# Summing |w2| with eight ones matmuls on TensorE instead of three halvings on GpSimd, with the steps ordered anew

## What was changed

`w2_halve` and its three semaphores go. `alpha_out` waits for `w2_abs_done` and runs one accumulating matmul for each of the eight blocks. Its diff names the loop variable `m`; `MT` is 8.

```diff
-            def w2_halve(n, p):
-                pool.wait_ge(w2_abs_done, 1)
-                for k in range(3):
-                    if k:
-                        pool.wait_ge(w2_halved[k - 1], 1)
-                    m = MT >> (k + 1)
-                    pool.tensor_tensor(w2_abs[:, 0:m, :], w2_abs[:, 0:m, :], w2_abs[:, m:2 * m, :], ALU.add)\
-                        .then_inc(w2_halved[k], 1)
...
             def alpha_out(n, p):
                 pe.wait_ge(zeros_ready, 1)
-                pe.wait_ge(w2_halved[2], 1)
+                pe.wait_ge(w2_abs_done, 1)
                 pe.wait_ge(xh_ready, B)
                 pe.wait_ge(xnT_ready, B)
-                mm(back_ps[:, 0:HID], [(ones_sq[:, :], w2_abs[:, 0, :])])\
+                mm(back_ps[:, 0:HID], [(ones_sq[:, :], w2_abs[:, m, :]) for m in range(MT)])\
                     .then_inc(alpha2_sum, 1)
```

The lists of all four engines are also put in another order. Their first parts, where the order differs most (ScalarE, GpSimd, VectorE, TensorE):

```diff
+            do(wx0_high_part, ROW0)
+            do(wx2_high_part, ROW0)
             do(x_high, ROW0)
             do(x_out, ROW0)
-            do(wx2_high_part, ROW0)
+            do(sign_in, ROW0)
             do(xpw_tanhs, ROW0)
             do(xp_tanhs, ROW0)
-            do(sign_in, ROW0)
-            do(wx0_high_part, ROW0)
+            do(gelu, ROW0, 0)
+            do(sign_out, ROW0)
+            do(gelu, ROW0, 1)
+            do(w_tanh, ROW0)
+            do(decay, ROW0)
             do(abs_out, ROW0)
+            do(r_out, ROW0)
+            do(x_high, ROW1)
             do(x_out, ROW1)
-            do(x_high, ROW1)
-            do(sign_out, ROW0)
-            do(w_tanh, ROW0)
-            do(gelu, ROW0, 0)
-            do(gelu, ROW0, 1)
-            do(decay, ROW0)
-            do(r_out, ROW0)
             do(k_out, ROW0)
...
             do(split_wx2, ROW0)
+            do(clear_rx, ROW0)
+            do(wx0_low_part, ROW0)
             do(ln_power, ROW1)
-            do(wx0_low_part, ROW0)
             do(mix_sum, ROW0, 0)
-            do(w2_halve, ROW0)
-            do(clear_rx, ROW0)
+            do(h_low, ROW0, 0)
+            do(h_low, ROW0, 1)
             do(mix_sum, ROW0, 1)
...
             do(split_wx0, ROW0)
+            do(ln_stats_step, ROW1)
             do(x_low, ROW0)
-            do(ln_stats_step, ROW1)
+            do(alpha_in, ROW0)
             do(ln_apply, ROW1)
             do(split_xpw, ROW0)
             do(shift, ROW0)
             do(split_xp, ROW0)
+            do(place_ww2, ROW0)
             do(mix, ROW0, 0)
-            do(place_ww2, ROW0)
-            do(alpha_in, ROW0)
-            do(centre_wv, ROW0)
             do(mix, ROW0, 1)
+            do(masks_in, ROW0)
             do(mix, ROW0, 2)
             do(mix, ROW0, 3)
+            do(mix, ROW0, 4)
+            do(centre_wv, ROW0)
+            do(take, ROW0)
             do(shift, ROW1)
...
             do(mix_rank, ROW0)
+            do(ffn1, ROW0, 0)
+            do(mus, ROW0, 0)
             do(x_transpose, ROW1)
-            do(mus, ROW0, 0)
-            do(ffn1, ROW0, 0)
+            do(ffn1, ROW0, 1)
+            do(mus, ROW0, 1)
             do(w_rank, ROW0)
+            do(mus, ROW0, 2)
             do(w_proj, ROW0)
-            do(mus, ROW0, 1)
-            do(ffn1, ROW0, 1)
-            do(mus, ROW0, 2)
+            do(ffn2, ROW0, 0)
+            do(ffn2, ROW0, 1)
             do(mus, ROW0, 3)
             do(r_proj, ROW0)
             do(mus, ROW0, 4)
-            do(ffn2, ROW0, 0)
+            do(ffn1, ROW0, 2)
             do(k_proj, ROW0)
-            do(ffn1, ROW0, 2)
             do(alpha_out, ROW0)
             do(v_proj, ROW0, 0)
-            do(ffn2, ROW0, 1)
+            do(ffn1, ROW0, 3)
             do(v_proj, ROW0, 1)
```

More of the change, by code:

```diff
@@ L205, in rwkv6_gated_ffn @@
         alpha1_sum = sem("alpha1_sum")
-        w2_halved = [sem(f"w2_halved{k}") for k in range(3)]
         alpha2_sum = sem("alpha2_sum")
@@ L558, in spread @@
                 last.then_inc(sx_ready[j], 1)
+            do(wx0_high_part, ROW0)
+            do(wx2_high_part, ROW0)
             do(x_high, ROW0)
             do(x_out, ROW0)
-            do(wx2_high_part, ROW0)
+            do(sign_in, ROW0)
             do(xpw_tanhs, ROW0)
             do(xp_tanhs, ROW0)
-            do(sign_in, ROW0)
-            do(wx0_high_part, ROW0)
+            do(gelu, ROW0, 0)
[3 more added lines that the diff above has]
+            do(decay, ROW0)
             do(abs_out, ROW0)
+            do(r_out, ROW0)
+            do(x_high, ROW1)
             do(x_out, ROW1)
-            do(x_high, ROW1)
-            do(sign_out, ROW0)
-            do(w_tanh, ROW0)
-            do(gelu, ROW0, 0)
-            do(gelu, ROW0, 1)
-            do(decay, ROW0)
-            do(r_out, ROW0)
             do(k_out, ROW0)
             do(gelu, ROW0, 2)
+            do(expand, ROW0, 0)
             do(v_out, ROW0, 0)
-            do(expand, ROW0, 0)
+            do(gelu, ROW0, 3)
+            do(y0_high, ROW1)
             do(v_out, ROW0, 1)
-            do(y0_high, ROW1)
             do(expand, ROW0, 1)
-            do(g_tanh, ROW0, 0)
-            do(gelu, ROW0, 3)
-            do(expand, ROW0, 2)
+            do(gelu, ROW0, 4)
             do(xpw_tanhs, ROW1)
             do(xp_tanhs, ROW1)
-            do(gelu, ROW0, 4)
-            do(g_tanh, ROW0, 1)
+            do(expand, ROW0, 2)
+            do(g_tanh, ROW0, 0)
             do(expand, ROW0, 3)
@@ L593, in _ @@
             do(gelu, ROW0, 6)
+            do(g_tanh, ROW0, 1)
+            do(gelu, ROW0, 7)
             do(expand, ROW0, 5)
-            do(gelu, ROW0, 7)
+            do(gelu, ROW1, 0)
             do(w_tanh, ROW1)
@@ L598, in _ @@
             do(decay, ROW1)
+            do(r_out, ROW1)
             do(spread, ROW0, 1)
[L600 to L603, removed]
             do(gelu, ROW1, 1)
             do(k_out, ROW1)
+            do(o_square, ROW0, 0)
+            do(o_square, ROW0, 1)
             do(gelu, ROW1, 2)
             do(expand, ROW1, 0)
+            do(expand, ROW1, 1)
             do(gelu, ROW1, 3)
-            do(expand, ROW1, 1)
+            do(expand, ROW1, 2)
             do(gelu, ROW1, 4)
-            do(expand, ROW1, 2)
             do(v_out, ROW1, 0)
             do(expand, ROW1, 3)
+            do(gelu, ROW1, 5)
+            do(expand, ROW1, 4)
             do(v_out, ROW1, 1)
-            do(expand, ROW1, 4)
-            do(gelu, ROW1, 5)
             do(expand, ROW1, 5)
             do(gelu, ROW1, 6)
+            do(o_affine, ROW0, 0)
             do(kt_out, ROW1)
             do(gelu, ROW1, 7)
+            do(o_affine, ROW0, 1)
+            do(g_tanh, ROW1, 0)
+            do(spread, ROW1, 1)
             do(z_tanh, ROW0)
-            do(spread, ROW1, 1)
-            do(o_affine, ROW0, 0)
-            do(o_affine, ROW0, 1)
             do(o_square, ROW1, 0)
             do(o_square, ROW1, 1)
-            do(g_tanh, ROW1, 0)
             do(g_tanh, ROW1, 1)
@@ L733, in _ @@
             do(split_wx2, ROW0)
+            do(clear_rx, ROW0)
+            do(wx0_low_part, ROW0)
             do(ln_power, ROW1)
-            do(wx0_low_part, ROW0)
             do(mix_sum, ROW0, 0)
-            do(w2_halve, ROW0)
-            do(clear_rx, ROW0)
+            do(h_low, ROW0, 0)
+            do(h_low, ROW0, 1)
             do(mix_sum, ROW0, 1)
-            do(h_low, ROW0, 0)
             do(mix_sum, ROW0, 2)
             do(mix_sum, ROW0, 3)
-            do(h_low, ROW0, 1)
+            do(mix_sum, ROW0, 4)
             do(h_low, ROW0, 2)
-            do(mix_sum, ROW0, 4)
             do(diagonal_in, ROW0)
+            do(k_step, ROW0, 0)
             do(h_low, ROW0, 3)
-            do(k_step, ROW0, 0)
+            do(h_low, ROW0, 4)
             do(k_step, ROW0, 1)
-            do(h_low, ROW0, 4)
             do(k_step, ROW0, 2)
@@ L753, in _ @@
             do(k_step, ROW0, 3)
+            do(h_low, ROW0, 6)
             do(mix_sum, ROW1, 0)
+            do(h_low, ROW0, 7)
             do(k_step, ROW0, 4)
             do(k_step, ROW0, 5)
-            do(h_low, ROW0, 6)
-            do(h_low, ROW0, 7)
+            do(h_low, ROW1, 0)
             do(mix_sum, ROW1, 1)
@@ L761, in _ @@
             do(mix_sum, ROW1, 3)
-            do(h_low, ROW1, 0)
+            do(h_low, ROW1, 1)
             do(o_power, ROW0, 0)
-            do(h_low, ROW1, 1)
             do(o_power, ROW0, 1)
@@ L768, in _ @@
             do(k_step, ROW1, 0)
-            do(z_bias, ROW0)
+            do(h_low, ROW1, 3)
             do(k_step, ROW1, 1)
-            do(h_low, ROW1, 3)
+            do(mix_sum, ROW1, 4)
+            do(k_step, ROW1, 2)
             do(h_low, ROW1, 4)
-            do(k_step, ROW1, 2)
             do(k_step, ROW1, 3)
@@ L777, in _ @@
             do(k_step, ROW1, 5)
-            do(mix_sum, ROW1, 4)
+            do(z_bias, ROW0)
             do(h_low, ROW1, 6)
@@ L1108, in _ @@
             do(split_xp, ROW0)
+            do(place_ww2, ROW0)
             do(mix, ROW0, 0)
-            do(place_ww2, ROW0)
-            do(alpha_in, ROW0)
```

(91 more changed lines are left out.)

## The computation

```python
xn = layernorm(x)
# attention: five data-dependent token mixes, a decay w, r, k, v, g, then a scan
xp  = tanh((xn + delta * mu0) @ W_x0.T)               # delta = shifted xn - xn
mus = einsum(xp, W_x2) + x_bias                       # mu_r, mu_w, mu_k, mu_v, mu_g
r, k, v, g = ((xn + delta * mu_i) @ W_i.T for i in "rkvg")
w   = -exp(tanh((xn + delta * mu_w) @ W_w1.T) @ W_w2.T + b_w2)
s   = (groupnorm(rwkv6_scan(r, k, v, w, bonus)) * silu(g)) @ W_o.T
# feed-forward: weights replaced by sign(w) * mean(|w|) over each row
h   = gelu(xn @ (alpha1 * sign(w1)).T + b1)
out = x + s * silu(h @ (alpha2 * sign(w2)).T + b2)    # alpha2[d] = mean_h |w2[d, h]|, 1024 values
```

## The kernel as it stood

| what | value |
|---|---|
| profiled execution, its own time | 140.7 us |
| span of its slowest core (core 2) | 138.8 us; the others 134.1 to 138.4 |
| busy: PE, DVE, ACT, POOL | 114.7 us (83%), 98.6 (71%), 86.9 (63%), 78.1 (56%) |
| chain that ended last, by engine | PE 64%, DVE 21%, issue 5%, DMA 4%, ACT 3%, POOL 1% |
| the three halvings on POOL | 28.77 to 33.3 us, x3, 4.4 us busy |
| |w2| on ACT (L547) | 1.93 us at 25.48 |
| `low_s` load: issued, then landing | 3.75 us, 9.2 us later |
| `w1_rows` load (into `vf`) | 8.57 us, 12.6 us later |
| `w2_cols` load (into `gate`) | 9.05 us, 15.0 us later |

### One profiled run, no edit

How to read it: one execution, slowest core, us unless ns; L and a number is a source line. 1 busy time by engine, 2 the same in 40 slices (tenths; PEclk the granted TensorE clock), 3 DMA queues, 4 the chain that set the end, 5 groups by cost and what they waited for, 6 DMA issues and landing times.

```text
span 138.8 us, 2917 instructions; the slowest of 8 cores (134.1 to 138.8 us)
## 1 busy us (share of the span) xinstructions
PE 114.7 (83%) x1125; PEld 69.1 (50%) x1125; DVE 98.6 (71%) x166; ACT 86.9 (63%) x138; POOL 78.1 (56%) x65
## 2 busy tenths in 40 slices
PE   3943997239569999998967999997999789999980
PEld 2412334015034677453643575755776555896560
DVE  0369945999778447598896879459368454979892
ACT  3006308998551598898964679649997958740800
POOL 4020630599399363554790896994989469039300
PEclk9998569985677999999997799999999999999999
DMA  2997999622000000001210000000000000000044
GB/s 47 262 274 238 335 336 300 175 50 52 17 0 5 0 0 0 0 7 47 57 43 9 2 5 0 5 0 0 0 5 0 0 7 5 0 0 0 5 154 151
DMA packets 7806, 8.99 MB, mean 65 GB/s; under 512 B 2288, under 2 KB 7024, under 8 KB 7408
## 3 DMA queue, kind: packets, MB, share of 16 engines
q1 hardware_dynamic: 7792, 8.80, 21.3%
HBM read 6.70 MB, written 1.05 MB: 56 GB/s over the span
## 4 chain that ended last, share of the span: by engine, by line
PE 64%; DVE 21%; issue 5%; DMA 4%; ACT 3%; POOL 1%; DVEq 0%; ACTq 0%; POOLq 0%
PE proj_ps L1203 18%; PE front_ps L1203 15%; PE back_ps L1203 12%; PE hid_ps L1203 9%; PE ffn_ps L1203 8%; DVE yy L859 5%; DMA xt<-in_x 4%; DVE PT L951 2%; DVE ww_z L1057 2%; DVE RK L965 2%; DVE alpha L1089 2%; PE front_ps L1457 1%; DVE wv_mean L1068 1%; DVE stats L792 1%; DVE xn L808 1%
## 5 line engine op out<-in xcount | busy, mean ns | idle before, releaser
L325 POOL TENSOR_TENSOR yy<-yy,xnT 128x1024 f32<-128x1024 f32 x10 | 22.7, 2276 | 3.3 <-DVE yy L859 3.3
L665 POOL TENSOR_TENSOR hl<-hf,hh 128x512 f16<-128x512 f32 x16 | 18.8, 1183 | 6.4 <-ACT hf L400 6.4
L419 ACT ACTIVATE Rx<-RK 32x256 f32<-32x256 f32 x48 | 20.2, 420 | 2.0 <-DVE RK L965 1.4
L400 ACT ACTIVATE hh<-hid_ps,b_s,alpha 128x512 f16<-128x512 f32 x16 | 12.5, 779 | 7.1 <-PE hid_ps L1203 5.3
L1203 PE MATMUL proj_ps<-yy,wp_f 128*128 128x512 f32 x32 | 16.6, 646 | 0.0
L859 DVE SCALAR_TENSOR_TENSOR yy<-front_ps,xb_s,delta 128x512 f32<-128x512 f32 x20 | 14.1, 744 | 3.1 <-PE front_ps L1203 3.1
L951 DVE COPY_PREDICATED PT<-masks_s,back_ps 128x512 f32<-128x512 uint8 x12 | 10.9, 906 | 5.9 <-PE back_ps L1203 4.4
L1203 PE MATMUL ffn_ps<-sign,hh 128*128 128x256 f16 x64 | 14.8, 273 | 0.0
L1203 PE MATMUL ffn_ps<-sign,hl 128*128 128x256 f16 x64 | 14.7, 272 | 0.0
L1203 PE MATMUL hid_ps<-xh,sign 128*128 128x512 f16 x32 | 13.0, 406 | 1.8 <-ACT sign L531 1.1
L656 POOL TENSOR_TENSOR RK<-RK,D 128x256 f32<-128x256 f32 x10 | 7.0, 697 | 11.1 <-PE back_ps L1203 11.1
(11 more groups left out here) (135 smaller groups left out, 239.1 us busy)
## 6 DMA issues: line engine op xcount, KB each, us to landing
xt<-in_x SPq DMA_DIRECT2D x2, 512.0 KB, 6.0
Rx<-in_w_cols SPq DMA_DIRECT2D x1, 1024.0 KB, 10.8
vf<-in_w_rows SPq DMA_DIRECT2D x1, 1024.0 KB, 12.6
gate<-in_w_cols SPq DMA_DIRECT2D x1, 1024.0 KB, 15.0
out_y<-xt SPq DMA_DIRECT2D x4, 256.0 KB, 2.1
yy<-in_wx SPq DMA_DIRECT2D x1, 640.0 KB, 8.1
xps<-xph SPq DMA_DIRECT2D x16, 32.0 KB, 1.9
xps<-xpl SPq DMA_DIRECT2D x16, 32.0 KB, 1.8
```

The costliest lines, as they stand in the source:

```text
L325: eng.tensor_tensor(mixed, mixed, xnT[:, p, :, 1:T + 1], ALU.add).then_inc(y_ready[o], 1)
L400: last = act.activation(dst[:, m % 2, :], hid_ps[:, :], ACT.Gelu, bias=b1_s[:, m:m + 1], scale=alpha1[:, m:m + 1])
L419: last = act.activation(dst, src, ACT.Copy)
L665: pool.tensor_tensor(hl[:, m % 2, :], hf[:, m % 2, :], hh[:, m % 2, :], ALU.subtract)\
```

## Timing with the edit

The edit saved 3.4% of the run time.

| | us |
|---|---|
| before | 140.56 (median of 10 runs, 139.71 to 141.08) |
| after | 135.9 (median of 11 runs, 134.76 to 137.09) |
| ratio | 0.9659, 95% interval 0.9629 to 0.969: faster |

The kernel became 4.7 us faster; 139.9 us was forecast, with 137.4 as the lower end of the range. Executions in which the cores of one die had a clearly lower granted clock over their whole span (0.80 to 0.87) are left out of every ratio.

What follows compares the result with a forecast made beforehand. VectorE's work between the first two mixes bounds steps up to about 40 us, then TensorE; +3.0 ones matmuls, -1.7 r projection, -1.7 ffn2 make -0.4, later order another -0.3: 139.9 us, range 137.4 to 142.6.

Steps and rivals of the forecast that it cites:

- Removing the halvings gives nothing, seven more ones matmuls cost 3.0 us: GpSimd's halvings end at 33.3 us, far before the ones matmul at 47.33; seven more matmuls add 3.0 us on TensorE.
- ScalarE's new order makes xh late: ScalarE splits wx2 before writing xh, so xh is there at 15.4 us; rank matmuls began at 13.83; 1.5 us lost.
- The first mix near 29 us, the second near 32: VectorE's |w1| reduction delays the first mix to about 29 us; the second starts near 32 instead of 35.70, nothing between.
- The r projection near 38.3 instead of 40.03, 1.7 us gained: TensorE's r projection starts earlier because the second mix does; 1.7 us gained, with the loss from late xh already included.
- Two ffn2 blocks go into TensorE's hole, 1.7 us: TensorE's hole of 4.2 us takes ffn2 for two blocks, 0.87 us each by the chain, gaining 1.7 us.
- the granted clock of 0.66 from 30 to 40 us: TensorE was 5.80 us busy of these ten; the clock was read as a mean between two levels, with no term.
- -0.3 us for the order behind the front: Later exchanges of levels and feed-forward steps were put at another -0.3 us, an estimate with a wide margin.
- the stall near 72 us and the lower clock after it: Behind the front; they may go or come back elsewhere, named as uncertainty of the -0.3 us, without their own size.
- The way to a slower kernel, 144.5 us: Late first mix shifts w_rank, exponential and r projection; front gain lost, ones matmuls and xh added; slower over 2%: 0.14.
- The 0.9 us that the forecast adds there for the late xh: In the slower case, 0.9 us of held-back xh goes on top of 3.0 us of ones matmuls.

Runs made afterwards that it cites:

- VectorE's front alone: Kernel before with ones matmuls, no halvings; only VectorE's list reordered: alpha_in during the rank matmul wait, place_ww2 before the first mix, centre_wv behind the fifth; 146.66 us, ratio 1.0419.

## Looking back

### Why the forecast was too small, step by step

The main cause of the gain is the new order of the front, up to the v projection of ROW0. With the ones matmuls alone the kernel took 143.7 us, 3.0 us more than before; with the front reordered too 138.6; with the back reordered as well 135.9. So the sum on TensorE costs 3.0 us, the front gives 5.1 and the order behind it 2.7.

The forecast had 0.7 us of gain and missed 4.0. It put the front at 3.4 us (1.7 for the earlier r projection, 1.7 for two feed-forward blocks in TensorE's hole) and the order behind it at 0.3. So 1.7 us of the miss lie in the front and 2.4, the larger part, behind it.

- **Removing the halvings gives nothing, seven more ones matmuls cost 3.0 us: right.** Alone they cost 3.0 us (ratio 1.0197, 1.0147 to 1.0246); the chain has 3.54 us for all eight. The reason given for the first half was that GpSimd waits for VectorE anyway. The traces add that VectorE waited for GpSimd as well: with the halvings gone, two 128x8 scalings fell from 1.26 and 1.93 us to 0.17 each, but the copies of ww2, now beside GpSimd's clearing of Rx, grew from 2.75 to 4.5 us, and the second mix came only 0.5 us earlier (33.5 against 34.0 on the mean of the cores).
- **ScalarE's new order makes xh late: right.** The copy ended at 15.43 us where 15.4 was forecast, and the rank matmuls began at 15.57 instead of 13.83.
- **The first mix near 29 us, the second near 32: right.** They began at 28.76 and 31.50. That nothing stands between them is what carries the front: with the centring of wv put back there, alone, the changed kernel took 2.8 us more. The forecast took the 9.6 us between the two mixes before (26.14 to 35.70) for VectorE's own work. By comparison with the same steps elsewhere some 5 us of it was waiting beside GpSimd: the copies of ww2 took 2.75 us and take 0.45 after, the two scalings 1.26 and 1.93, and 0.17 each where no long GpSimd step lies beside them. It does not work without the other lists: with VectorE's front alone the kernel took 146.7 us, 3.0 worse than with the ones matmuls alone, and VectorE waited 7.70 us for the second mus, which TensorE's list had behind w_rank.
- **The r projection near 38.3 instead of 40.03, 1.7 us gained: right in kind, too small.** It began at 37.30 on the core of the page, and on the mean of the cores at 36.2 instead of 38.5, 2.3 us. The second mix came 3.9 us earlier by the same mean, so not all of that reaches the r projection.
- **Two ffn2 blocks go into TensorE's hole, 1.7 us: right in kind, too large.** They stand there, 1.75 us, ahead of the r projection. From the end of the r projection to the first copy of v a core took 9.52 us on average with the ones matmuls alone and 8.36 with the new front, 1.2 less; behind that copy the new front changed nothing (71.6 us, with the full clock, in both).
- **Where it failed, in the front: the clock had no term in the sum, and gave 1.1 us.** The forecast read the granted clock of 0.66 from 30 to 40 us, called it a mean between the two levels (2.4 and 1.2 GHz), and then counted only when things start. But the r projection, the same instructions, took 3.07 us on average before and 1.95 after. Before, TensorE was 5.80 us busy of these ten on the slowest core, in short steps with waits between them; after, 8.49 at a clock of 1.00 on the slowest. Filling those waits with 23 matmuls that nobody reads, in the kernel before and with no step earlier, left the start of the r projection alone, shortened it to 1.91 us, and brought the first copy of v 1.1 us forward; the kernel took 137.7 us against 140.3 (ratio 0.9838, 0.9777 to 0.9898), and what it gained beyond the 1.1 us did not come in the front. "TensorE: Matmul & The Clock Gate" of the Trainium skill, Part 1, puts it that "the default state is throttled, and activity releases the throttle"; the filled waits agree: 1.00 from 30 to 40 us on six of eight cores with them, 0.66 to 0.71 on all eight without.
- **Where it failed most: -0.3 us for the order behind the front, which gave 2.7.** From the first copy of v to the last square of ROW1 a core took 71.6 us in the old order, or 73.1 where its clock fell near 75 us, and 69.8 in the new one, on every core. Before, three cores of eight were of the slow kind, with the new front and the old back five, with the new order none. The metric is the slowest core, so one such core can cost 1.5 us; why it is some cores and not others stays open. The forecast named the stall near 72 us and the lower clock after it, and gave both no number of their own. That stall is a wait of TensorE of 1.94 to 1.98 us. It is there on all 40 cores of the five profiled kernels with the old back, behind an `r_step` of VectorE that takes 2.6 us beside GpSimd's `mix_sum`, and on none of the 24 cores of the three with the new back, where that step takes 0.85. The low clock near 75 us is on 16 of those 40 cores and on none of the 24.
- **The way to a slower kernel, 144.5 us, because the late first mix drags w_rank and the r projection along:** it did not come, but it exists. It is what the kernel with VectorE's front alone did: first mix and w_rank late, the r projection at 41.5 us on average, 146.7 us in all. The 0.9 us that the forecast adds there for the late xh comes from no row; the rank matmuls were 1.7 us late.

The front and the clock are not two separate gains. The first copy of v came 4.9 us earlier with the new front than with the ones matmuls alone: 2.5 from the earlier start of the r projection, 1.2 from its length, which is the clock, and 1.2 between it and the copy. The matmuls that nobody reads gave the 1.1 us of the clock a second time, in the old order.

Open: with the new order behind the old front a core took 72.4 us in the same stretch and not 69.8, although TensorE's wait and the low clock were gone there too, and the kernel gained at most 0.5 us (143.2 against 143.7), which these runs do not tell from nothing. One ffn2 block (0.87 us) less is done ahead of it; what makes up the rest was not tried. Nor was it tried to move that one `r_step` or `mix_sum` alone: that the wait lets the clock fall is read from the traces, and why it falls on some cores and not on others they do not show.

### What to carry to other kernels

Where the granted clock of a stretch is below 1 and TensorE's work there lies on the chain, put a term for it into the sum: take the same instruction's length at either level from the trace. Moving a step out of one engine's way pays only if the other engine's list asks for the result in the new order too, so read the next consumer's place in its list first. With many cores look at the stretches of every core, not of the slowest alone: where the clock falls on some of them, those can set the time of all. A VectorE step that takes longer than its like elsewhere in the trace may be waiting beside GpSimd; read its length against both before it is counted as work.

### What the runs showed of the hardware

- The granted clock is a per-core event with the same program: near 75 us three of eight cores of the kernel before had 0.83 over ten microseconds and five had 1.00. Where it fell, the same stretch of work took 1.5 us longer. The wait of 1.95 us ahead of it was on all eight.
- Matmuls that nobody reads, put into TensorE's waits, made the whole kernel 1.6% faster (ratio 0.9838), though they are extra work on the engine with the highest share. The granted clock from 30 to 40 us was 1.00 on six of eight cores with them, 0.66 to 0.71 on all eight without.
- A short VectorE instruction can last until the GpSimd instruction beside it ends. The 128x8 scaling in centre_wv takes 0.17 us where GpSimd had just ended (the kernel with VectorE's front alone, core 3). In the kernel before it took 1.93 us and ended at 35.06 us, GpSimd's clearing of Rx at 35.04; in the changed kernel it took 1.48 and ended at 43.25, GpSimd's mix_sum at 43.22; with centre_wv put back it took 1.48 and ended at 31.86, the mix_sum at 31.83. So what a VectorE step costs, 1.5 us here, hangs on GpSimd's list too. Larger steps show it too: the copies of ww2 took 2.75 us before and 0.45 after, and the `r_step` near 70 us 2.64 us beside a `mix_sum` that ended 0.3 us ahead of it, against 0.84 after. "SBUF — State Buffer" of the Trainium skill, "Who interferes with whom", says that VectorE and GpSimd share a port pair under an exclusive lock, which VectorE needs in its 2-port modes (a copy or a `tensor_scalar` can be in one) or with two inputs in SBUF beside a GpSimd instruction that reads it, and that whichever comes second "fully blocks"; the three ends above agree.
